# Layer-0 folds ahead of gathers on GpSimd, and later weight chunks loaded in pairs

## The diff under test

On GpSimd the folds of chunks 1 to 8 are spread between the gathers, each ahead of where it was or level with it. The last part of x is cut in two, and the loads of chunk 3 and 4 come before parts of x. From chunk 6 on the table of weights holds two chunks side by side, so that one load brings 1 MB in rows of 8 KB with one semaphore for both, issued when the chunk three before the first has landed. ScalarE, VectorE and TensorE follow the new order, and the low-rank products of layer 0 come after chunk 5 rather than chunk 4.

```diff
@@ -39,10 +39,12 @@
 HI, LO = 0, 1
 
 
-X_PARTS = ((0, 2), (2, 4), (4, KT))
+X_PARTS = ((0, 2), (2, 4), (4, 6), (6, KT))
 FIRST1 = KT
 FIRST2 = 2 * KT
 CHUNKS = FIRST2 + B * KT
+
+IN_PAIRS = 6
 
 
 SLOT_OF_PAIR = {0: FIRST2, 1: FIRST2 + 2, 2: 0, 3: None, 4: 2, 5: 4, 6: 6, 7: 8, 8: 10, 9: 12, 10: 14,
@@ -86,7 +88,7 @@
     return chunk + 1
 
 
-def build(nc, first, xt, wa, w2, a0, a1, b0, b1, w3, bias, mask, out):
+def build(nc, first, xt, wa, wp, w2, a0, a1, b0, b1, w3, bias, mask, out):
     ctx = ExitStack()
     with ctx:
         def sb(name, shape, dt):
@@ -244,7 +246,8 @@
 
         def landed(chunk):
             if chunk < FIRST2:
-                return w_in[chunk], 16
+
+                return w_in[chunk if chunk < IN_PAIRS else chunk - chunk % 2], 16
             if chunk in SINGLES:
                 return single_in[SINGLES.index(chunk)], 16
             n = (chunk - FIRST2) // 2
@@ -285,6 +288,11 @@
                         sp.wait_ge(*landed(chunk - AHEAD))
                     sp.dma_start(raw_chunk(chunk), wa[chunk - 1]).then_inc(w_in[chunk], 16)
 
+            def load_pairs(*firsts):
+                for chunk in firsts:
+                    sp.wait_ge(*landed(chunk - 3))
+                    sp.dma_start(raw_chunk(chunk, 2), wp[(chunk - IN_PAIRS) // 2]).then_inc(w_in[chunk], 16)
+
             def place_biases(layer):
                 if layer > 0:
                     sp.wait_ge(y0_done, TILES)
@@ -306,16 +314,18 @@
             load_x(1)
             sp.wait_ge(w_in[0], 16)
             load(2)
+            sp.wait_ge(first_left_in, 16)
+            load(3)
+            load_x(2)
+            load(4)
             sp.wait_ge(index_ready, 1)
-            sp.wait_ge(first_left_in, 16)
-            load_x(2)
-            sp.wait_ge(w_in[1], 16)
-            load(3)
+            load_x(3)
+            load(5)
             sp.dma_start(bias_in_sb[:, :], bias).then_inc(bias_in, 16)
             sp.dma_start(mask_sb[:, :], mask).then_inc(mask_in, 16)
-            load(*range(4, 10))
+            load_pairs(6, 8)
             place_biases(0)
-            load(*range(10, FIRST2))
+            load_pairs(10, 12, 14)
             place_biases(1)
             for b in range(B - 1):
                 sp.wait_ge(out_ready, parts_before(b + 1))
@@ -376,24 +386,27 @@
             pool.wait_ge(ident_ready, 1)
             fold(0)
             pool.wait_ge(index_ready, 1)
+            fold(1)
             gather_a(0, 0)
+            fold(2)
             gather_a(0, 1)
-            fold(1)
+            fold(3)
             gather_a(0, 2)
+            fold(4)
             gather_a(0, 3)
             gather_b(0)
-            fold(2)
+            fold(5)
             gather_w3(0)
             gather_w3(1)
-            fold(3)
+            fold(6)
             gather_a(1, 0)
             gather_a(1, 1)
-            fold(4)
+            fold(7)
             gather_a(1, 2)
             gather_a(1, 3)
-            fold(5, 6)
+            fold(8)
             gather_b(1)
-            fold(7, 8, 9, 10)
+            fold(9, 10)
             fold(11, 12)
             load_w2(0)
             fold(13)
@@ -501,21 +514,23 @@
             take_x(0)
             act.wait_ge(folded, 1)
             nc.scalar.copy(split_cols(0, HI, 0), raw_chunk(0)[:, landed_cols(0, 0)]).then_inc(w_hi, 1)
+            weights(1)
             take_x(1)
-            weights(1, 2)
+            weights(2, 3)
             take_x(2)
-            weights(3)
+            weights(4)
+            take_x(3)
+            weights(5)
             bias_upper()
-            weights(4)
             lora_a(0)
+            weights(6)
             lora_b(0)
-            weights(5)
             move_low(0)
-            weights(6)
+            weights(7)
             low_again(0)
-            weights(7)
+            weights(8)
             lora_a(1)
-            weights(8, 9, 10)
+            weights(9, 10)
             take_rows(0)
             weights(11)
             take_sums()
@@ -669,19 +684,20 @@
             first_lower(0)
             weights(1)
             take_x(1)
-            weights(2)
+            weights(2, 3)
             take_x(2)
-            weights(3)
+            weights(4)
+            take_x(3)
+            weights(5)
             bias_lower()
-            weights(4)
             lora_a(0)
+            weights(6)
             lora_b(0)
             mix_matrices()
-            weights(5)
             take_low(0)
-            weights(6, 7)
+            weights(7, 8)
             lora_a(1)
-            weights(8, 9, 10)
+            weights(9, 10)
             weights(11)
             take_sums()
             take_rows()
@@ -857,11 +873,10 @@
 
             warm_up()
             layer0_first()
-            for k in range(1, 5):
+            for k in range(1, 6):
                 layer0(k, range(TILES))
             low_products(0, xs)
-            for k in (5, 6):
-                layer0(k, range(TILES))
+            layer0(6, range(TILES))
             layer0(7, (0,))
             lora0(0)
             layer0(7, (1,))
@@ -920,7 +935,9 @@
 
     w0_rows = w0.T.reshape(KT, P, FEATS)
     w1_columns = w1.reshape(KT, P, KT, P).transpose(0, 3, 2, 1).reshape(KT, P, FEATS)
-    wa = np.concatenate([w0_rows[1:], w1_columns])
+    wa = w0_rows[1:IN_PAIRS]
+    wp = np.ascontiguousarray(np.concatenate([w0_rows[IN_PAIRS:], w1_columns]).reshape(-1, 2, P, FEATS)
+                              .transpose(0, 2, 1, 3)).reshape(-1, P, 2 * FEATS)
     w2 = np.ascontiguousarray(np.asarray(L2_cond_weight).transpose(0, 2, 1).reshape(MATS2, PAIRS_OF, 2, P, FEATS)
                               .transpose(0, 1, 3, 2, 4)).reshape(MATS2 * PAIRS_OF * P, 2 * FEATS)
 
@@ -933,7 +950,7 @@
     scale = np.repeat(np.asarray(L0_cond_scaling_factors), RANK)[:, None]
     b0 = np.ascontiguousarray(np.concatenate([b_table(L0_cond_lora_b_weights, N_LORA[0]), scale], axis=1))
     shared = {
-        "wa": wa, "w2": w2,
+        "wa": wa, "wp": wp, "w2": w2,
         "a0": a_table(L0_cond_lora_a_weights, N_LORA[0]), "a1": a_table(L1_cond_lora_A_w, N_LORA[1]),
         "b0": b0, "b1": np.ascontiguousarray(b_table(L1_cond_lora_B_w, N_LORA[1])),
         "w3": np.asarray(L3_cond_weights).reshape(CONDS * ROWS, ROWS),
```

## The computation

```python
x                      # (32, 64, 1024) float32
# layer 0: weight (1024, 1024), bias, adapter of rank 16 chosen per batch, with a scale
x = x + (x @ W0.T + b0 + scale[id0] * (x @ A0[id0].T) @ B0[id0].T)
# layer 1: the same with 32 adapters and no scale
x = x + (x @ W1.T + b1 + (x @ A1[id1].T) @ B1[id1].T)
# layer 2: a whole matrix (1024, 1024) chosen per batch, out of 8
x = x + x @ W2[id2].T
# layer 3: a (64, 64) matrix chosen per batch mixes the 64 rows
x = x + einsum('bct,bcd->bdt', x, W3[id3])
```

## Baseline

| | |
|---|---|
| median of 3 runs | 108.65 us (108.23 to 110.12) |
| the profiled execution | 108.75 us, span of its slowest core 106.9 us |
| span of the cores | 104.5 to 106.9 us |
| mean granted TensorE clock | 0.976 to 0.998 |
| busy, TensorE matmul | 94.6 us (88%) |
| busy, VectorE | 87.3 us (82%) |
| busy, ScalarE | 67.6 us (63%) |
| busy, GpSimd | 63.0 us (59%) |
| moved by DMA | 28.61 MB, mean 268 GB/s |
| chain that ended last | PE 34%, DVE 32%, POOL 17%, DMA 6%, issue 4% |

### Its profile

One profiled execution on the slowest core, in us unless ns is written; L12 is line 12 of the kernel. 1 busy time (PEld: TensorE's weight loads), 2 busy tenths in 40 slices (PEclk: granted clock), 3 DMA queues, 4 the chain that ended last, 5 costly groups with the idle time before them and its releaser, 6 DMA issues.

```text
span 106.9 us, 1461 instructions; the slowest of 8 cores (104.5 to 106.9 us)
## 1 busy us (share of the span) xinstructions
PE 94.6 (88%) x532; PEld 81.0 (76%) x532; DVE 87.3 (82%) x99; ACT 67.6 (63%) x84; POOL 63.0 (59%) x62
## 2 busy tenths in 40 slices
PE   4879593797999999999999999999999999999930
PEld 4755363475876789999999999998888888897820
DVE  5272244456999999899999999989999999999990
ACT  4024307319668967699499695329996992979140
POOL 2007888988993169849869595848999880000000
PEclk9999999999999999999999999999999999999998
DMA  2989999998799977899999999997799999994025
GB/s 33 245 282 339 152 274 311 235 243 332 257 283 257 276 287 208 267 403 297 313 294 340 355 346 346 319 386 273 227 346 282 309 282 306 331 368 95 6 46 150
DMA packets 6263, 28.61 MB, mean 268 GB/s; under 512 B 920, under 2 KB 1040, under 8 KB 4336
## 3 DMA queue, kind: packets, MB, share of 16 engines
q0 software_dynamic: 2928, 17.89, 52.1%
q1 hardware_dynamic: 3328, 10.63, 34.0%
HBM read 27.45 MB, written 1.05 MB: 266 GB/s over the span
## 4 chain that ended last, share of the span: by engine, by line
PE 34%; DVE 32%; POOL 17%; DMA 6%; issue 4%; ACT 2%; DVEq 1%; SPq 0%; ACTq 0%; POOLq 0%
DVE lower L586 26%; PE psum L798 14%; POOL a_stage L332 9%; PE psum L802 7%; DMA raw<-first 6%; DVE raw L659 4%; PE psum L748 4%; POOL raw L353 4%; PE psum L786 3%; POOL w_stage L332 3%; ACT upper L448 2%; PE psum L756 2%; PE psum L814 1%; PE psum L776 1%; PE psum L813 1%
## 5 line engine op out<-in xcount | busy, mean ns | idle before, releaser
L586 DVE TENSOR_TENSOR lower<-raw,upper 128x1024 fp32r<-128x1024 f32 x47 | 59.6, 1321 | 10.3 <-ACT upper L448 10.1
L448 ACT CAST upper<-raw 128x1024 fp32r<-128x1024 f32 x47 | 46.9, 1050 | 14.7 <-POOL raw L353 10.2
L332 POOL DMA_INDIRECT raw<-w,index_sb x17 | 25.2, 1480 | 3.2 <-issue 2.2
L818 PE MATMUL psum<-upper,xs 128*128 128x512 f32 (+1 forms) x72 | 20.8, 376 | 0.2 <-DVE lower L586 0.2
L818 PE MATMUL psum<-lower,xs 128*128 128x512 f32 (+1 forms) x72 | 20.2, 367 | 0.0
L748 PE MATMUL psum<-upper,xs 128*128 128x512 f32 x56 | 14.6, 399 | 4.6 <-ACT upper L448 4.6
L353 POOL TENSOR_TENSOR raw<-raw,ident_plain 128x128 f32<-128x128 f32 x16 | 10.7, 672 | 11.4 <-DMA raw<-first 6.6
L748 PEld LDWEIGHTS psum<-upper,xs 128*128 128x128 f32 x56 | 10.1, 188 | 8.3 <-issue 6.4
L360 POOL TENSOR_TENSOR raw<-raw,ident_plain 128x256 f32<-128x256 f32 x11 | 11.9, 1081 | 6.8 <-DMA raw<-w,index_sb 6.7
L818 PEld LDWEIGHTS psum<-lower,xs 128*128 128x128 f32 x72 | 13.0, 188 | 2.2
L818 PEld LDWEIGHTS psum<-upper,xs 128*128 128x128 f32 x72 | 12.3, 188 | 2.8 <-DVE lower L586 0.4
(11 more groups left out here) (71 smaller groups left out, 97.6 us busy)
## 6 DMA issues: line engine op xcount, KB each, us to landing
raw<-wa SPq DMA_DIRECT2D x15, 512.0 KB, 6.7
out<-raw SPq DMA_DIRECT2D x3, 256.0 KB, 3.0
raw<-first SPq DMA_DIRECT2D x1, 555.5 KB, 4.7
raw<-xt SPq DMA_DIRECT2D x1, 512.0 KB, 7.5
raw<-w,index_sb POOLq DMA_INDIRECT x17, 11.6
raw<-first SPq DMA_DIRECT2D x1, 256.0 KB, 6.7
raw<-xt SPq DMA_DIRECT2D x1, 256.0 KB, 7.8
out<-raw SPq DMA_DIRECT2D x2, 128.0 KB, 2.5
```

Of the source, the lines that this page charges most:

```text
L332: return nc.gpsimd.indirect_dma_start(out=to, out_offset=None, in_=table, in_offset=bass.IndirectOffsetOnAxis(ap=index_sb[0:rows_in, colum ...
L448: nc.scalar.copy(split(chunk, HI), raw_chunk(chunk)).then_inc(w_hi, 1)
L586: nc.vector.tensor_tensor(split(chunk, LO), raw_chunk(chunk), split(chunk, HI), ALU.subtract).then_inc(w_lo, 1)
L818: return nc.tensor.matmul(y2_ps(b, n), x2[:, k, b].rearrange("p s r -> p (s r)"), split(FIRST2 + b * KT + k, part)[:, PARTS[b][n]], start= ...
```

## A guess before measuring

From 8 to about 38 us, GpSimd's order of work and, behind it, the loads were taken as the bound. Of some 4 us won in layer 0, 2 to 2.5 would reach the end: 108.65 - 2.3 = 106.3 us, range 104.2 to 108.3.

## Timing with the edit

Change in run time: +2.4%.

The changed kernel took 112.66 us (110.86 to 115.39, 10 runs) against 109.3 us for the kernel before (108.23 to 110.43, 10 runs). The ratio is 1.0238, with a 95% interval of 1.0183 to 1.0293. The kernel is slower beyond the noise; whether by over 2% the interval leaves open.

What follows compares the result with a forecast made beforehand.

Steps and rivals of the forecast that it cites:

- Most of TensorE's 4.6 us of waiting goes, and layer 0 ends about 4 us earlier: Layer 0: at most one gather ahead of most early folds removes most of TensorE's 4.6 us wait; about 4 us won.
- Before fold(1) stand two gathers: 2.6 us: GpSimd's queue, layer 0: gathers of 1.10 and 0.95 us, with 0.3 us of issue each, precede fold(1): 2.6 us.
- VectorE and the loads set the end, so only 2 to 2.5 of 4 us reach it: Program end: VectorE, busy 31.5 of the last 35 us, needs weights to run earlier; 2 to 2.5 us expected.
- A request sooner wins 2.2 us of transfer time: Loads, 32 to 45 us: DMA engines busy for 0.83; earlier requests can win the missing 0.17, 2.2 us.
- Rows of 8 KB may add a few tenths: Weight loads: rows of 8 KB may add a few tenths to the 2.2 us won by earlier requests.
- the rival that a pair delays fold 12 for 110.1 us: Layer-2 gathers: fold(12) also needs chunk 13, about 2 us later; 110.1 us if reordering wins half a us; no separate chance.

## Afterwards

### Why the prediction was wrong

The prediction was 106.3 us, and 104.2 to 108.3 as its range; the kernel took 112.66 us, and it forecast a gain where there is a loss of 2.4%.

**The main cause.** Folds and gathers share GpSimd's in-order queue, and the queue is full from 8 to 30 us. Folds put first push the gathers back, and the end of layer 0 stands behind the gathers. The folds of the early chunks did come sooner: by medians over the eight cores TensorE began chunk 6 at 28.1 us instead of 31.6. But table B of layer 0's adapter was issued at 18.2 to 20.6 us instead of 12.8 to 15.2, and the last gather of the layer-1 adapter at 29.1 to 31.2 us instead of 23.0 to 25.4. That costs in three places:

- VectorE works off the low-rank sum, which needs table B, before it makes the lower part of chunk 7. TensorE waited 1.7 to 2.6 us for that part on seven cores and began on it at a median of 34.8 us, against 35.4 before: nearly all of the lead was gone.
- After these waits TensorE's clock fell. The same products, from the lower part of chunk 7 to the mix of rows that stands between layers 0 and 1, took 5.7 to 6.7 us at a granted clock of 0.60 to 0.72 on six cores, and 4.15 us at 1.00 on all eight before.
- ScalarE, whose queue is in order too, waited 0.9 to 6.4 us for the layer-1 adapter, with two weight chunks and layer 0's rows behind it. On three cores, the slowest among them, this held up the mix.

Layer 1 so started at a median of 45.8 us instead of 43.2. With nine of these gathers issued by SyncE as plain loads, and everything else of the change kept, the ratio was 1.0015 (0.9965 to 1.0064) and layer 1 started at 42.5 us; with the new order and single loads in place of the pairs it was 1.0174 (1.0071 to 1.0277). The new order also makes the queue idle: fold 1 and fold 2, now at its head, waited 2.3 and 2.0 us for their chunks on the slowest core, and GpSimd's busy time in 8 to 20 us fell from a median of 10.2 us to 9.0 over the cores. The trace has 0.9 to 1.8 us of GpSimd's own time for each gather. The Trainium skill, "GPSIMD Engine Reference", section "When to use GPSIMD", says that a pair of its cores generates the descriptors of the DMAs issued through it; the busy time in the trace agrees.

**"Most of TensorE's 4.6 us of waiting goes, and layer 0 ends about 4 us earlier".** This is the step that failed, in its second half. The named waits did shrink, to 2.4 us on the slowest core, and 3.4 us were won up to chunk 6. But layer 0 ended later: the mix behind it began at a median of 41.5 us instead of 39.6. The 4.6 us was treated as removable, when the same queue also had eleven gathers to issue in that time. Only the items that moved ahead were looked at, and not those that moved behind, nor what the last chunk of the layer waits for.

**"Before fold(1) stand two gathers: 2.6 us".** Putting the fold ahead of them won less, a median of 1.5 us over the cores (10.2 to 8.7 us). It was overlooked that a fold at the head of the queue waits for its load: fold 1 waited 0.5 to 2.3 us on all eight cores. The gathers ahead of it had in part filled a wait that was needed anyway.

**"VectorE and the loads set the end, so only 2 to 2.5 of 4 us reach it".** Wrong for the two kernels: the rest of the program took 62.1 to 62.3 us from the start of layer 1 on all eight cores of both. A shift of layer 1 passes to the end whole. It doesn't in every variant: with nine gathers out of GpSimd's queue four cores took 62.2 to 62.4 us for the rest and four took 63.2 to 64.0, early starters and late ones among both. With GpSimd's old order in the changed kernel it was 63.9 to 65.2 us on the four cores whose first layer-2 gather was issued only 2.0 us ahead of layer 1, against 4.7 us or more in the kernel before.

**"A request sooner wins 2.2 us of transfer time".** The slack was that of one core: the busy share of the DMA engines in 32 to 45 us was 0.83 on the slowest core, but 0.76 to 0.98 over the eight, with a median of 0.90, and 0.92 after the change. The first layer-2 gather was issued at 34.8 to 38.3 us, against 34.2 to 39.6, with medians of 37.1 and 37.3: hardly sooner.

**"Rows of 8 KB may add a few tenths", and the rival that a pair delays fold 12 for 110.1 us.** With the old order and pairs alone the ratio was 1.0136 (1.0053 to 1.0218). The median core stayed (106.1 against 105.9 us) and the slowest rose by about 1 us: there the pair of chunks 10 and 11 held its folds for 5.2 us and the layer-2 gathers began at 42.15 us. So that mechanism exists, on the unlucky core. In the full change it doesn't show, since the layer-2 gathers there were not later. The Trainium skill, "DMA: Bandwidth & Descriptors", section "Bandwidth", advises batches of 1 MiB or more, by figures taken with GpSimd issuing; these 1 MB loads, issued by SyncE, won nothing that the runs show, and no run shows rows of 8 KB by themselves.

**What stays open.** Moving back the users of the late gathers, with GpSimd's queue as changed, gave 1.0126 (1.0077 to 1.0175), and the adapter's conversion alone 1.0128 (0.9998 to 1.0258). So about half of the loss goes with ScalarE's queue, by point values only: the intervals are wide, and in the first of these TensorE got a new wait of 3.2 us for the low-rank sum. How the rest is shared out between the late low-rank sum, the pairs and the lower clock wasn't isolated by a run. A rival for part of it is the new order of the low-rank work itself: its products now come after chunk 5 rather than chunk 4, so that TensorE has one chunk less to work on while VectorE makes the sum. In the kernel before TensorE had no wait there; with the nine gathers out of GpSimd's queue it still waited 1.5 to 2.6 us for chunk 7's lower part on all eight cores. Leaving only these products where they were wasn't tried. Taking the gathers out also turned indirect transfers into plain ones, and that part wasn't tried alone. That GpSimd's old order within the changed kernel took 1.0305 shows only that the orders of the engines belong together: GpSimd then waited 5.3 us for VectorE to free the buffer of table B.

### What to carry to other kernels

A wait behind an in-order queue that is full isn't removed by moving its items, it is handed on: list what every moved item pushes back, and who needs that next, above all on engines that are themselves in order. A lead in the middle of a stage counts only if the stage's last item is ready earlier too. An item that waits for a transfer belongs behind work that is ready, not ahead of it. When the slowest of eight cores is the metric, look at the spread over the cores: a larger load with one semaphore can leave the median core alone and still cost on the slowest.

### What the runs showed of the hardware that was not expected

TensorE's clock fell inside layer 0 in the changed kernel. In 32 to 45 us the granted clock was 1.00 on all eight cores before, and 0.74 to 0.87 on six of them after. The windows of core 1 after the change (start and end, length, busy PE, PEld, DVE, ACT, POOL, clock, DMA, GB/s) show it:

```profile
30.00:32.00 2.00, 0.33 (x2) 0.00 (x0) 1.69 (x3) 1.95 (x4) 1.57 (x2) 1.00 0.95 236
32.00:34.00 2.00, 1.17 (x4) 0.67 (x4) 1.87 (x6) 0.69 (x1) 1.87 (x4) 1.00 1.08 307
34.00:36.00 2.00, 0.01 (x1) 0.00 (x0) 1.90 (x4) 1.35 (x2) 0.52 (x1) 0.73 0.94 297
36.00:38.00 2.00, 1.57 (x4) 1.28 (x5) 1.51 (x2) 0.00 (x0) 1.16 (x2) 0.50 1.00 291
38.00:40.00 2.00, 2.00 (x6) 1.52 (x5) 0.96 (x2) 1.62 (x3) 1.82 (x3) 0.50 0.73 217
40.00:42.00 2.00, 2.00 (x8) 1.60 (x7) 2.00 (x3) 1.98 (x4) 0.82 (x1) 0.57 0.93 346
```

TensorE worked 0.33 us of 30 to 32, 1.17 us of 32 to 34 and 0.01 us of 34 to 36, and then ran its work of 36 to 40 us at 0.50, the lower of its two levels, 1.2 instead of 2.4 GHz. The Trainium skill, "TensorE: Matmul & The Clock Gate", section "What's actually happening", says that the clock is set by how busy the engine has been; the trace agrees. So a wait in layer 0 can cost more than its own length: on this core the products from chunk 7's lower part to the mix took 6.67 us at 0.60, and 4.15 us at 1.00 before the change, 2.5 us more for the same work, where layer 1 started 4.05 us later. On the six cores where the clock fell the products took 1.6 to 2.5 us longer. It isn't the whole loss: core 0 has a mean clock of 0.999 after the change and still took 108.6 us, with its wait at the mix. The clock also fell there on four cores of the kernel with nine gathers out of GpSimd's queue, and on none with the old order of all engines and pairs alone.
